# Attention on one core: all logits on one row half of TensorE, all maximum items on the other

**Trace summary.** How to read it: one execution, slowest core, us unless ns; L and a number is a source line. 1 busy time by engine, 2 the same in 40 slices (tenths; PEclk the granted TensorE clock), 3 DMA queues, 4 the chain that set the end, 5 groups by cost and what they waited for, 6 DMA issues and landing times. The chain is left out here.

```text
span 5100.8 us, 158030 instructions
## 1 busy us (share of the span) xinstructions
PE 4402.7 (86%) x61720; PEld 1799.5 (35%) x61720; DVE 3352.4 (66%) x5892; ACT 2760.0 (54%) x5354; POOL 1286.2 (25%) x3157
## 2 busy tenths in 40 slices
PE   2595999989899998989898989898989899588888
PEld 1362333333333333333333333333333233155555
DVE  7443665666666666656666656665656566599998
ACT  1262665666666666656666656665656566322222
POOL 0001333333333333333333333333333333200000
PEclk6697998999999999989999999998999899799999
DMA  2243323232323233333333232323232323100000
GB/s 87 91 162 95 86 77 84 70 84 75 85 75 85 75 84 80 82 76 77 82 79 87 73 84 72 86 75 79 76 83 71 82 75 76 44 13 13 12 13 14
DMA packets 580613, 372.60 MB, mean 73 GB/s; under 512 B 404577, under 2 KB 532449, under 8 KB 578017
## 3 DMA queue, kind: packets, MB, share of 16 engines
q0 software_dynamic: 289792, 200.33, 16.0%
q1 hardware_dynamic: 288114, 168.03, 11.8%
q10 hardware_dynamic: 2544, 2.76, 0.2%
HBM read 324.28 MB, written 44.64 MB: 72 GB/s over the span
## 5 line engine op out<-in xcount | busy, mean ns | idle before, releaser
L980 DVE CUSTOM_DVE_ANT_0 half_out<-p_max,sum_tab 128x1024 bf16<-128x1024 f32 x2048 | 2458.0, 1219 | 1465.0 <-PE p_max L810 1463.7
L957 ACT ACTIVATE probs<-p_log 128x512 f32<-128x512 f32 x4096 | 2262.6, 597 | 1433.8 <-PE p_log L831 1432.1
L821 PE MATMUL p_log<-q_log,k_log 50*32 50x512 f16 x16384 | 1469.6, 402 | 295.1 <-PEq L798 271.5
L831 PE MATMUL p_log<-bias_win,pick 64*32 64x512 f16 x16384 | 1464.5, 398 | 2.1 <-issue 2.1
L810 PE MATMUL p_max<-k_max,q_max 48*32 48x512 f16 x16384 | 1292.2, 394 | 58.0 <-PEq L798 55.9
L841 PE MATMUL p_acc<-probs,v_st 128*32 128x512 f32 x8192 | 1164.5, 642 | 34.0 <-PEq L798 33.9
L821 PEld LDWEIGHTS p_log<-q_log,k_log 50*32 50x32 f16 x16384 | 479.3, 92 | 1529.7 <-issue 1431.3
L810 PEld LDWEIGHTS p_max<-k_max,q_max 48*32 48x32 f16 x16384 | 464.0, 98 | 338.6 <-issue 128.0
L1022 POOL DMA_DIRECT2D bias_win<-g_scr x512 | 347.6, 681 | 578.9 <-PE p_log L831 528.8
L831 PEld LDWEIGHTS p_log<-bias_win,pick 64*32 64x32 f16 x16384 | 447.4, 94 | 68.9 <-issue 8.8
L841 PEld LDWEIGHTS p_acc<-probs,v_st 128*32 128x32 f32 x8192 | 169.5, 110 | 509.3 <-issue 509.3
(11 more groups left out here) (131 smaller groups left out, 2942.5 us busy)
## 6 DMA issues: line engine op xcount, KB each, us to landing
bias_win<-g_scr POOLq DMA_DIRECT2D x512, 316.0 KB
sum_tab<-g_sum_scr POOLq DMA_DIRECT2D x64, 496.0 KB
k_max<-k_scr SPq DMA_DIRECT2D x256, 96.0 KB
q_max<-q_scr SPq DMA_DIRECT2D x512, 48.0 KB
k_log<-k_scr SPq DMA_DIRECT2D x512, 48.0 KB
q_log<-q_scr SPq DMA_DIRECT2D x512, 48.0 KB
q_scr<-part SPq DMA_DIRECT2D x32, 384.0 KB, 2.4
k_scr<-part SPq DMA_DIRECT2D x32, 384.0 KB, 2.7
```

The source lines that it names most:

```text
L821: nc.tensor.matmul(p_log[g * COLS:(g + 1) * COLS, bank_of(POS_LOG[kt]), :], k_log[r * ROWS:r * ROWS + rows, at:at + COLS], q_log[r * ROWS: ...
L831: last = nc.tensor.matmul(p_log[g * COLS:(g + 1) * COLS, bank_of(POS_LOG[kt]), :], pick[r * ROWS:(r + 1) * ROWS, :], bias_win[r * ROWS:(r ...
L957: nc.scalar.activation(probs[:, kt, :], p_log[:, bank_of(POS_LOG[kt]), :], ACT.Exp).then_inc(s_bank, 1)
L980: nc.vector.tensor_tensor_reduce(out=half_out[:, x % 2, :], in0=p_max[:, x % 2, :], in1=sum_tab[:, h % 2, at:at + HW], scale=1.0, scalar=- ...
```

**Old kernel.**

| what | us |
|---|---|
| time, median of 3 runs | 5114.59 (5095.86 to 5118.16) |
| profiled execution: time, span | 5102.62, 5100.8 |
| TensorE matmuls busy | 4402.7 (86%) |
| VectorE, ScalarE, GpSimd busy | 3352.4, 2760.0, 1286.2 |
| L821 logit products: busy; idle time ahead of them; of that, ended by a wait of TensorE's sequencer at L798 | 1469.6; 295.1; 271.5 |
| L831 bias: busy; idle | 1464.5; 2.1 |
| L810 maximum items: busy; idle | 1292.2; 58.0 |
| L841 values: busy; idle | 1164.5; 34.0 |
| L980 row maximum on VectorE, 2048 times: busy; mean of one | 2458.0; 1.219 |
| L957 exponential on ScalarE, 4096 times: busy; mean of one | 2262.6; 0.597 |
| mean granted clock of TensorE | 0.924 |

**Task.**

```python
# b = 4, l = 2048, d = 256, H = 16 heads of HD = 16
proj = jnp.einsum('bld,ed->ble', h, w_in)
k_, v_, q_ = (proj[..., :d], proj[..., d:2*d], proj[..., 2*d:])
logits = jnp.einsum('bhld,bhmd->bhlm', q, k) * scale + bias[None]   # bias depends on l - m only
attn = jax.nn.softmax(logits, axis=-1)
out = jnp.einsum('bhlm,bhmd->bhld', attn, v)
x = x + ga * out
...                       # then a layer norm and a feed-forward block with FP4 rounding
```

**Change tried.** All logits (products and bias) go to the row half that starts at row 64, all maximum items to the half at row 0. The item's two rounds are put between the rounds of every other key tile. Each operand is loaded for one half only, so every load of query rows, key rows and windows, and every store of shift rows, is one DMA instead of two. GpSimd stores the shift rows ahead of `finish` instead of behind it, and ScalarE copies the accumulator two exponentials earlier.

```diff
-        half_of = lambda kt: 1 - kt // 2 % 2
+        MAX_SIDE, LOG_SIDE = 0, ROWS
...
-            Q_DMAS, SHIFT_DMAS, WIN_DMAS, K_DMAS, V_DMAS = 2, 2, 2, 2, 1
+            Q_DMAS, SHIFT_DMAS, WIN_DMAS, K_DMAS, V_DMAS = 1, 1, 1, 1, 1
...
-                        for r in range(2):
-                            sp.dma_start(rows[r * ROWS:r * ROWS + STACK],
-                                         scr[b, :, h * HD:(h + 1) * HD, at:at + width]).then_inc(done, 16)
+                        sp.dma_start(rows[side:side + STACK], scr[b, :, h * HD:(h + 1) * HD, at:at + width]).then_inc(done, 16)
...
-                    def max_item(i, x, p):
-                        r, hf, at = 1 - x % 2, x // TPC, x % TPC * P
-                        for part in range(HB):
+                    def max_part(x, p, part):
+                        hf, at = x // TPC, x % TPC * P
+                        to = hf * HW + part * CH
+                        for g in range(GROUPS):
+                            last = nc.tensor.matmul(..., tile_position=(MAX_SIDE, g * COLS))
+                        if part == HB - 1:
+                            last.then_inc(s_mx[x % 2], 1)
...
+                        for j in range(NQ):
+                            first, q = j * QUAD, (j + 2) % NQ
...
+                            for n in range(QUAD):
+                                kt, x = first + n, 2 * j + n // 2
+                                item = more and n % 2 == 0
+                                bank(kt)
                                 log_products(p, kt)
+                                if item:
+                                    slot(x)
+                                    max_part(x, p, 0)
                                 log_bias(p, kt)
-                                if kt == first and half == 0 and (j >= 2 or not begins):
+                                if item:
+                                    max_part(x, p, 1)
+                                if n == 0 and has_values:
...
                                     values(q)
-                            if more:
...
-                                max_item(i, x, p)
...
-                            if kt == 2 * QUAD - 2 and i:
+                            if kt == QUAD and i:
                                 copy_acc(i - 1)
...
-                        for r in range(2):
-                            pool.dma_start(bias_win[r * ROWS:(r + 1) * ROWS, i % 2, :],
+                        pool.dma_start(bias_win[LOG_SIDE:LOG_SIDE + ROWS, i % 2, :],
...
+                        if i < STEPS - 1:
+                            store_shift(i + 1)
                         if i >= LEAD + 1:
                             finish(i - LEAD - 1)
-                        if i < STEPS - 1:
-                            store_shift(i + 1)
```

More of the change, by code:

```diff
@@ L616, in adaln_block_kernel @@
         of_step = lambda i: (i // (B * NC), i // NC % B, i % NC)
-        half_of = lambda kt: 1 - kt // 2 % 2
+        MAX_SIDE, LOG_SIDE = 0, ROWS
         def logged(i, kt):
-            return (NT * i + kt // QUAD * QUAD) // 2 + kt % 2 + 1
+            return NT * i + kt + 1
         def turned(i, out_rows_too):
@@ L662, in adaln_block_kernel @@
             s_mx = [sem(f"s_mx{r}") for r in range(2)]
-            s_log = [sem(f"s_log{r}") for r in range(2)]
+            s_log = sem("s_log")
             s_slot, s_row, s_mg, s_sh, s_shT = (sem(n) for n in ("s_slot", "s_row", "s_mg", "s_sh", "s_shT"))
@@ L674, in _ @@
                     nc.vector.tensor_copy(ident_h[:], ident[:])
-                    for r in range(2):
[L676 to L680, removed]
+                    at = LOG_SIDE
+                    nc.vector.tensor_copy(pick[at:at + COLS, :], ident[at:at + COLS, at:at + COLS])
+                    at += COLS
+                    nc.vector.tensor_single_scalar(pick[at:at + COLS, :], ident[at:at + COLS, at:at + COLS],
+                                                   1.0 / LO_SCALE, ALU.mult)
                 @block.gpsimd
@@ L687, in _ @@
                     pool.wait_ge(s_setup, 2)
-                    for r in range(2):
-                        at = r * ROWS + COLS
-                        nc.gpsimd.memset(k_log[at:at + COLS, :], SHIFT_SCALE)
+                    nc.gpsimd.memset(k_log[LOG_SIDE + COLS:LOG_SIDE + 2 * COLS, :], SHIFT_SCALE)
             TP = P // NC
@@ L697, in _, with load_rows @@
                 def _(sp):
-                    def load_rows(scr, rows, i, at, width, done):
+                    def load_rows(scr, rows, side, i, at, width, done):
                         h, b, _ = of_step(i)
-                        for r in range(2):
-                            sp.dma_start(rows[r * ROWS:r * ROWS + STACK],
-                                         scr[b, :, h * HD:(h + 1) * HD, at:at + width]).then_inc(done, 16)
+                        sp.dma_start(rows[side:side + STACK], scr[b, :, h * HD:(h + 1) * HD, at:at + width]).then_inc(done, 16)
                     def load_q_log(i):
-                        load_rows(q_scr, q_log[:, i % 2, :], i, i % NC * CH, CH, s_qlog[i % 2])
+                        load_rows(q_scr, q_log[:, i % 2, :], LOG_SIDE, i, i % NC * CH, CH, s_qlog[i % 2])
                     def load_q_max(s):
-                        load_rows(q_scr, q_max[:, s % 2, :], s, s % NC * CH, CH, s_qmax[s % 2])
+                        load_rows(q_scr, q_max[:, s % 2, :], MAX_SIDE, s, s % NC * CH, CH, s_qmax[s % 2])
                     def load_k_log(i, j):
                         at = j * QUAD * P
-                        load_rows(k_scr, k_log[:, at:at + QUAD * P], i, at, QUAD * P, s_klog[j])
+                        load_rows(k_scr, k_log[:, at:at + QUAD * P], LOG_SIDE, i, at, QUAD * P, s_klog[j])
                     def load_k_max(s, hf):
-                        load_rows(k_scr, k_max[:, hf * HW:(hf + 1) * HW], s, hf * HW, HW, s_kmax[hf])
+                        load_rows(k_scr, k_max[:, hf * HW:(hf + 1) * HW], MAX_SIDE, s, hf * HW, HW, s_kmax[hf])
                     def load_values(i, j):
@@ L723, in logits_done @@
                     def logits_done(i, j):
-                        sp.wait_ge(s_log[1], logged(i, j * QUAD + 1))
-                        sp.wait_ge(s_log[0], logged(i, j * QUAD + 3))
+                        sp.wait_ge(s_log, logged(i, j * QUAD + 3))
                     def items_done(i, count):
@@ L770, in _ @@
                             if c == 3 and follows and j == NQ - 1:
-                                sp.wait_ge(s_log[1], logged(i, j * QUAD))
+                                sp.wait_ge(s_log, logged(i, j * QUAD))
                                 load_values(i + 1, 0)
@@ L774, in _ @@
                                 if j == 0:
-                                    sp.wait_ge(s_log[1], logged(i, 0))
+                                    sp.wait_ge(s_log, logged(i, 0))
                                     load_values(i, 1)
                                 if j == 1:
-                                    sp.wait_ge(s_log[1], logged(i, QUAD))
+                                    sp.wait_ge(s_log, logged(i, QUAD))
                                     load_values(i, 2)
@@ L802, in past @@
                         pe.sem_inc(s_pturn, 1)
-                    def max_item(i, x, p):
-                        r, hf, at = 1 - x % 2, x // TPC, x % TPC * P
-                        for part in range(HB):
[L808 to L814, removed]
+                    def max_part(x, p, part):
+                        hf, at = x // TPC, x % TPC * P
+                        to = hf * HW + part * CH
+                        for g in range(GROUPS):
+                            last = nc.tensor.matmul(p_max[g * COLS:(g + 1) * COLS, x % 2, part * CH:(part + 1) * CH],
+                                                    q_max[MAX_SIDE:MAX_SIDE + STACK, p, at + g * COLS:at + (g + 1) * COLS],
+                                                    k_max[MAX_SIDE:MAX_SIDE + STACK, to:to + CH],
+                                                    start=True, stop=True, tile_position=(MAX_SIDE, g * COLS))
+                        if part == HB - 1:
+                            last.then_inc(s_mx[x % 2], 1)
                     def log_products(p, kt):
-                        r, rows = half_of(kt), STACK + SHIFT_ROWS
+                        rows = STACK + SHIFT_ROWS
                         for g in range(GROUPS):
@@ L821, in log_products @@
                             nc.tensor.matmul(p_log[g * COLS:(g + 1) * COLS, bank_of(POS_LOG[kt]), :],
-                                             k_log[r * ROWS:r * ROWS + rows, at:at + COLS],
-                                             q_log[r * ROWS:r * ROWS + rows, p, :],
-                                             start=True, stop=False, tile_position=(r * ROWS, g * COLS))
+                                             k_log[LOG_SIDE:LOG_SIDE + rows, at:at + COLS],
+                                             q_log[LOG_SIDE:LOG_SIDE + rows, p, :],
```

(63 more changed lines are left out.)

**Effect.** Run time went down by 7.5%.

The changed kernel takes 4729.64 us (median of 4 runs, 4714.29 to 4730.22) against 5114.28 us before: 0.9247 of it, with an interval of 0.9218 to 0.9276. It is 385 us faster, inside the predicted range and 80 us above the predicted 4650 us.

What follows compares the result with a forecast made beforehand. The prediction took TensorE, busy 86% of the span, to set the attention's pace. From 5114.28 us, 380 us of stalls with half clock and 85 us of bubbles were to go, giving 4650 us, range 4440 to 4860 us.

Steps and rivals of the forecast that it cites:

- stalls at the starts of steps, and the half clock behind them: TensorE's idle time ahead of products, 271.5 us, with half clock about 430 us; halved loads remove 85 to 90%, 380 us.
- SyncE's issue of the maximum keys held up the query rows: SyncE spends 8.80 us issuing four maximum-key loads, delaying the next query rows; two issues fewer free some 4.4 us.
- the interleaving saves 50 to 100 us: In each quad of key tiles, 0.05 to 0.1 us of bubbles go, 50 to 100 us over 1024 quads.
- the item's wait would hold up the logits: Between a tile's products and bias, 0.3 us waiting at 2048 items costs 600 us, about 5250 us; slower has chance 0.08.
- the early store of the shift rows adds little: Shift rows stored sooner protect the gain from the halved loads but add little of their own.
- the second term, 85 us saved: Bubbles removed from the quads of key tiles by the interleaving, put into the sum at 85 us.

**Why the prediction was right in its sum and wrong in two of its steps.**

The attention runs 256 steps of one head, one batch and 512 queries each. A step has four quads of four key tiles, and once a quad TensorE multiplies with the values, on all 128 rows. A maximum item is two rounds of matmuls that feed the row maximum of a later step.

**The main cause.** Halving the transfers made the gain: bias windows, shift rows and new keys landed before TensorE needed them, and its waits at the starts of steps went, with the half clock behind them. With every load of query rows, key rows and bias windows and every store of shift rows issued twice again, and nothing else changed, the kernel took 5400.65 us (one run) instead of 4729.64 us. TensorE was idle 295.1 us ahead of the logit products before the change and 17.4 us after it; 483 us of the attention ran at half clock before and 33 us after.

**That stalls at the starts of steps, and the half clock behind them, were the loss: right, and a little too small.** The prediction put them at 430 us from one sampled stall and let 380 us go. By the two traces 278 us of idle time and about 198 us of half clock went, 476 us, almost all that there was. The Trainium skill (TensorE: Matmul & The Clock Gate, HAM oscillation — how this bites in real kernels) describes the same chain, waits for DMA ahead of the matmuls that let the clock fall and the matmuls behind them run cold; the trace agrees, with a granted clock of 0.50 behind a stall of 5.7 us, and 0.94 over the attention before against 1.00 after.

**That SyncE's issue of the maximum keys held up the query rows: wrong.** The prediction read a timeline line of 8.80 us for four loads of maximum keys as SyncE being busy with issuing, and the next query rows as late for that. Each issue takes 0.69 us, and the rest is a wait of the program between two pairs; after the change the joined line is still 7.86 us long while TensorE does not stall. In the sampled stall, 5.74 us up to 2039.19 us, the query rows had landed 15.3 us before TensorE started, and the last transfer on the semaphore of the bias windows and shift rows 0.44 us before. Over all stalls TensorE waited for two things. In the third of the four steps of a head and batch it started 0.44 us after the last landing on that semaphore. With GpSimd's transfers, windows and shift rows, alone doubled, the kernel took 5031.1 us, 301 us more, and all 68 idle starts stood behind that semaphore. In the first of the four steps it started 0.29 us after the first quad's new key rows. With SyncE's query and key rows alone doubled it took 4849.75 us, 120 us more, and all 34 idle starts stood behind those key rows. The reason can be read from the times. A step at full clock takes 13.2 us, and from the issue of a step's windows, once the step two before has freed the buffer, to the last landing on their semaphore took 13.8 us before the change (median of the third steps) and 10.2 us after. The new key rows took 11.7 us from issue to landing before and 8.9 us after.

**Whether the losses of the two queues add up: the prediction said nothing of it, and they do not.** Windows and shift rows doubled cost 301 us, key and query rows 120 us, both 671 us, 250 us above the sum. GpSimd's transfers slow SyncE's: with only GpSimd's transfers doubled, the loads of value rows, which SyncE issues as before, took 8.0 us from issue to landing instead of 6.7 us, and TensorE's wait ahead of the values rose from 18.8 to 76.2 us. The Trainium skill (DMA: Bandwidth & Descriptors, Queues, rings and completion order) says that a DMA engine takes turns between the queues that have work for it; the slower value loads agree. Part of the 250 us is a wait that only both doublings together bring: the first item of 57 steps waited for maximum keys, 116.8 us in all, against 0.9 us or less with either doubled alone. How the rest divides is not shown.

**That the interleaving saves 50 to 100 us: wrong in sign.** A quad of key tiles grew from 2.95 us to 3.09 or 3.40 us. With the items put back behind two whole key tiles, and all else as changed, the kernel took 4625.93 us, so the interleaving costs 104 us. The count of eight rounds per quad on the logits' half was right; missed was that the item's waits now stand between a tile's products and its bias, directly ahead of the values, which need all rows. The rest of the change did bring a saving of the forecast size, in another place: with the items put back, a step without a stall takes 12.93 us against 13.18 us before the change, 64 us over 256 steps, and nearly all of it lies in the third quad, ahead of the output's transposes.

**That the item's wait would hold up the logits, the prediction's way to a slower kernel: it happens, for another reason and at a smaller price.** The prediction feared waiting for VectorE. But at 2041.83 us, where one item starts 0.45 us behind the products, VectorE had been done with its slot of PSUM since 2040.34 us. In the trace's records of TensorE's sequencer the three tokens that this item takes (query rows, key rows, slot; a token is a semaphore that is waited for and counted down) stand at 2041.420, 2041.571 and 2041.722 us, 0.15 us apart, with nothing left to wait for. Ahead of items with two tokens the median delay is 0.30 us, with one 0.15 us. So taking a token costs 0.15 us even when it lies ready. Against the run with the items put back, the first three quads of a step are longer by just that: medians of 0.45 us with three tokens, 0.30 us with two, and 0.11 to 0.15 us with one. No run changed the number of tokens alone.

**That the early store of the shift rows adds little: right.** With the store put back behind the output of an earlier step the kernel took 4711.91 us against 4729.64 us, no different.

**The sum.** 476 us removed, less 115 us by which steps without a stall grew (13.18 to 13.63 us, 256 times), leaves 361 us; the attention became 369 us shorter and the kernel 385 us faster. The forecast of 4650 us was close in part by luck, because two errors partly cancelled: more stall went than the 380 us put down, and the second term, 85 us saved, was a loss of 115 us.

**What stays open.** With all transfers doubled and the items back behind two key tiles the kernel took 5183.43 us, 1.5% more than before the change with the same number of transfers, although its steps without a stall are shorter (12.93 against 13.18 us). It waits longer at the starts of steps (311 against 260 us) and works longer at half clock (651 against 427 us); why the waits grow was not settled. Halving the transfers halved both their number and their bytes, and no run separates the two. That ScalarE copies the accumulator two exponentials earlier was not tried by itself.

**What to carry to other kernels.**

A length in a timeline that joins several issues contains the waits between them: look at one issue alone before calling a queue blocked, and find the landing that comes last before the stall ends. Where matmuls already overlap on two halves of the array, keep waits, even those that are always fulfilled, away from the stretch ahead of a matmul that needs the whole array. And count a stall of TensorE with the work at half clock behind it: here that added about 198 us to 278 us.

**What the runs showed of the hardware that was not expected.**

Taking a ready token (a semaphore that is waited for and counted down) costs TensorE's sequencer 0.15 us. It showed at the first item of a quad, where the sequencer had just waited for a free bank (freed at 2041.24, taken at 2041.27, products at 2041.38 us). It did not show at the second item of a quad, which waits for one too and started 0.41 us ahead of the products of its tile (median of 1008). The 0.44 and 0.29 us from the last landing to the first product also differ by 0.15 us, and the program takes one more token behind the windows than behind the key rows.

Matmuls on one row half start ahead of matmuls on the other that come earlier in the program. In the kernel after, the item of the third key tile starts at 2046.50 us, ahead of the bias of the second tile at 2046.69 us, though the program has it behind that bias and the third tile's products. All 1008 such items start ahead of that bias, by 0.19 us in the median. The Trainium skill (TensorE: Matmul & The Clock Gate, The mechanism) says that matmuls start and end strictly in program order; the start times here do not agree, and the measurement decides. The item's end is signalled late, though: its last round starts at 2046.73 us and lasts 0.39 us, but VectorE begins on it only at 2047.63 us, 0.11 us after the end of the third tile's bias (2047.13 us and 0.39 us), which the program has ahead of that round.
